# A macaron block on one core: the router judged in attention's loop, later rests of W2, tile rows added on TensorE, and a break in the stores behind the 8th, 16th and 24th

## The chip, the cores and the metric

One core of a Trainium2 chip. The metric is the device time of the whole program in microseconds; the kernel before takes 447.92 us, the median of three runs (447.67 to 450.07).

## What is computed

1,024 tokens of 256 numbers pass three residual steps, each behind a layer norm:

```python
x = x + 0.5 * ffn(layernorm(x))
x = x + attention(layernorm(x))        # gated linear attention, 2 heads of 128, chunks of 64
x = x + 0.5 * ffn(layernorm(x))        # the same weights as the first

def ffn(x):
    shared = silu_and_mul(x @ shared_gate_up.T) @ shared_down.T     # 704 wide
    shared = shared * sigmoid(x @ sgate.T)
    top_w, top_ids = top_k(softmax(x @ gate.T), 4)                  # of 16 experts
    return shared + sum over e of coef[e] * (silu_and_mul(x @ w13[e].T) @ w2[e].T)   # 176 wide
```

In attention a rate f = sigmoid(x Wk) decays the state, the key is 1 - exp(log sigmoid(f)), and the output goes through an RMS norm with a weight (normw) and through Wo.

## The kernel before, in words

The tokens lie in eight tiles of 128 (NT; HT is four of them, a half). An expert layer (f is 0 or 1) has these stages.

*Router and dispatch.* VectorE judges each half of the tokens (`judge`, line 1033), chooses the four experts (`choose`, 1040) and works out places (`places`, 1075), for which TensorE adds ranks over the tokens (`ranks`, 399). GpSimd then stores each token's row four times into a buffer in DRAM named slots, sorted by expert: 32 indirect stores of 128 rows (`dispatch`, 898, the store is line 907). In front of a tile in BREAKS it waits until all earlier stores have landed. A table tells which expert each of 47 tiles of slots (TL) belongs to (`tables`, 1109, and `over_partitions`, 409, on TensorE).

*Shared expert.* 12 units (`unit_in`, `unit_out` on TensorE; `unit` on ScalarE and VectorE), nine of them (FRONT) ahead of the slots and three behind. `shared_sums` (1027) adds the first finished half to the tokens on VectorE at line 1024.

*Slots.* SP loads 47 tiles of slots once the last store has landed. For each, TensorE turns the tile (471), ScalarE copies it and VectorE keeps the residue of that copy (`left`, 1143), since each float product is made of parts: a main part and a rest of both the weights and the data. VectorE multiplies the hidden part (`hidden`, 1122 to 1131) and keeps its rest (`rest`, 1137); ScalarE writes the result and GpSimd stores it by token into rows in DRAM (`results`, 914).

*Weights.* In the first layer SP loads W13 (WR) and W2 (MR) while the dispatch runs. ScalarE copies them to main parts, and VectorE subtracts to get the rests: `part` (1001) with line 1020 for W13 and 1012 for W2's second part, ML, in pieces set by W2_LAST.

*Tail.* SP loads the four rows of each token tile (`WR<-rows` in the trace, 512 KB a tile). The four are added by GpSimd and VectorE (tiles in PAIRED: line 953, then 1173), by VectorE alone (1172, 1173), or by TensorE with an identity (tiles in BY_PE: `rows_summed`, 453, line 459); `combine` (1162) adds them to the tokens. In the first layer `tail` (1183) then normalises tile by tile (`stats`, `scale`), ScalarE makes the rates (`rates`, 700) and copies the turned tiles (`copied`, 708), and attention's keys (line 579) begin on TensorE. SP loads attention's weights behind the rows of tile 3.

*Attention.* A loop over the token tiles on each engine, with the norm of the second expert layer inside. Behind it the second router.

The order of the work is written out by hand on each engine's queue; nothing is moved by a scheduler. The part that sets VectorE's and TensorE's order in an expert layer:

```python
            def ffn(f):                      # VectorE
                choose(f, 1)
                unit(f, 0)
                places(f, 1)
                tiles_of(f)
                unit(f, 1)
                tables(f)
                ...
                shared_sums(f, 1, FRONT)
                slots(f)
                tail(f)
```

## Time and profile before

| what | value |
|---|---|
| median of three runs | 447.92 us (447.67 to 450.07) |
| profiled execution, its own time | 448.59 us |
| span from the first to the last instruction | 446.8 us |
| mean granted TensorE clock | 0.968 of full speed |
| busy: TensorE, VectorE, ScalarE, GpSimd | 404.2, 300.1, 201.8, 188.1 us |

The stages of the profiled execution: norm and router to 22 us, dispatch of the first layer beside the shared units to about 78, slots to 182, tail and norm to 213.7, attention to 266, router to 277, dispatch of the second layer to 323, slots to about 425, the tail to the end. In a row of the timeline the columns are start and duration in us, engine, line, operation, what it writes from what it reads, and how many; in brackets stands the idle time of the engine just before, and what ended it.

### The profile page before, as it was taken

What the parts mean: (1) busy time and instruction counts of PE and PEld (TensorE: products, weight loads), DVE (VectorE), ACT (ScalarE), POOL (GpSimd) and SP (SyncE); (2) the same over time, 40 slices, a digit from 0 to 9 for tenths busy, and PEclk for the clock granted to TensorE, in tenths of its full rate; (3) what the DMA queues carried; (4) which work ended last, traced back from release to release, by engine and by line L of the source; (5) the groups of instructions that cost most, each with busy time, mean ns of one, the idle gap of its engine ahead of it and who ended that gap; (6) DMA issues with size and microseconds to landing.
All of it is one profiled execution on the core that took longest, in us unless ns stands there. A gap on an engine that the chain in (4) does not pass through costs nothing.

```text
span 446.8 us, 8747 instructions
## 1 busy us (share of the span) xinstructions
PE 404.2 (90%) x2239; PEld 325.5 (73%) x2239; DVE 300.1 (67%) x943; ACT 201.8 (45%) x564; POOL 188.1 (42%) x199
## 2 busy tenths in 40 slices
PE   5978993599999999988977989799999999999996
PEld 3644552599999999564557975465579999999954
DVE  5657987277777776287497657545777777777637
ACT  2224563266666666223846643001136666666510
POOL 0074856044454545331054311766504444454532
PEclk9999997599999999989999989889999999999999
DMA  7999951344444442580000009722244444444167
GB/s 246 341 258 387 354 168 67 106 130 137 149 133 150 134 144 75 181 336 2 0 0 1 0 13 372 266 95 103 88 115 137 141 140 138 144 136 150 61 245 262
DMA packets 41023, 68.17 MB, mean 153 GB/s; under 512 B 5072, under 2 KB 32208, under 8 KB 40976
## 3 DMA queue, kind: packets, MB, share of 16 engines
q1 hardware_dynamic: 33392, 45.84, 33.0%
q0 software_dynamic: 7584, 21.77, 13.8%
q8 instruction: 22, 0.36, 0.4%
q14 instruction: 25, 0.20, 0.1%
HBM read 42.42 MB, written 25.17 MB: 151 GB/s over the span
## 4 chain that ended last, share of the span: by engine, by line
PE 64%; DVE 10%; POOL 8%; DMA 8%; issue 5%; ACT 2%; SPq 1%; DVEq 0%; POOLq 0%
POOL slots L907 8%; PE ps L486 7%; PE ps L490 7%; PE ps L487 7%; PE ps L449 5%; PE ps L471 5%; PE ps L426 3%; DMA slots<-XR,pos 3%; DMA WR<-rows 3%; PE ps L431 3%; PE ps L519 3%; PE ps L518 2%; PE ps L497 2%; PE ps L516 2%; PE ps L514 2%
## 5 line engine op out<-in xcount | busy, mean ns | idle before, releaser
L914 POOL DMA_INDIRECT rows<-ar,idx x94 | 90.2, 960 | 118.0 <-ACT ar L762 117.4
L907 POOL DMA_INDIRECT slots<-XR,pos x64 | 69.0, 1079 | 71.4 <-DVE pos L1084 38.1
L486 PE MATMUL ps<-WH,xt 128*128 x188 | 69.1, 369 | 0.4 <-issue 0.4
L487 PE MATMUL ps<-WL,xt 128*128 x188 | 60.9, 325 | 0.0
L449 PE MATMUL ps<-WS,ar 128*128 128x256 f32 (+1 forms) x192 | 48.7, 401 | 8.9 <-DVE ar L996 7.9
L1127 DVE SCALAR_TENSOR_TENSOR ar<-ps,XR,ar 128x112 f32<-128x112 f32 x94 | 31.4, 334 | 37.6 <-ACT ar L756 37.4
L449 PEld LDWEIGHTS ps<-WS,ar 128*128 128x128 f32 (+1 forms) x192 | 37.4, 198 | 25.7 <-issue 13.6
L1143 DVE TENSOR_TENSOR xl<-ps,xt 128x256 fp32r<-128x256 f32 x94 | 39.9, 424 | 22.3 <-ACT xt L751 10.0
L756 ACT ACTIVATE ar<-ps 128x176 f32<-128x176 f32 x94 | 29.9, 318 | 51.7 <-PE ps L490 51.7
L745 ACT ACTIVATE ar<-ps 128x512 f32<-128x512 f32 (+1 forms) x24 | 14.3, 596 | 79.1 <-PE ps L426 70.3
L426 PE MATMUL ps<-XT,WS 128*128 128x512 f32 x96 | 47.8, 621 | 1.8 <-ACT sgt L739 1.0
L471 PE MATMUL ps<-cst,XR 128*128 128x128 f32 x188 | 36.5, 277 | 11.7 <-issue 11.4
L490 PE MATMUL ps<-WH,xl 128*128 x188 | 45.8, 325 | 0.0
L762 ACT ACTIVATE ar<-ps 128x256 f32<-128x256 f32 x94 | 36.1, 385 | 21.3 <-PE ps L519 21.3
L751 ACT ACTIVATE xt<-ps 128x256 fp32r<-128x256 f32 x94 | 35.5, 379 | 19.9 <-PE ps L471 19.8
L1137 DVE TENSOR_TENSOR hl<-ps,hh 128x256 fp32r<-128x256 f32 x94 | 38.9, 414 | 1.2 <-ACT hh L767 1.2
L431 PE MATMUL ps<-XT,WS 128*128 128x512 f32 x80 | 38.8, 608 | 0.0
L767 ACT ACTIVATE hh<-ps 128x256 fp32r<-128x256 f32 x94 | 36.3, 386 | 0.9 <-PE ps L498 0.7
L486 PEld LDWEIGHTS ps<-WH,xt 128*128 128x128 f32 x188 | 35.9, 191 | 0.7 <-issue 0.6
L487 PEld LDWEIGHTS ps<-WL,xt 128*128 128x128 f32 x188 | 36.2, 192 | 0.0
L514 PE MATMUL ps<-MH,hh 112*128 x94 | 34.2, 364 | 0.1
L471 PEld LDWEIGHTS ps<-cst,XR 128*128 128x128 f32 x188 | 24.0, 143 | 12.8 <-issue 11.8
(171 smaller groups left out, 844.9 us busy)
## 6 DMA issues: line engine op xcount, KB each, us to landing
XR<-slots SPq DMA_DIRECT2D x94, 144.0 KB, 2.1
WR<-w SPq DMA_DIRECT2D x8, 1408.0 KB, 17.2
WR<-rows SPq DMA_DIRECT2D x16, 512.0 KB, 6.9
slots<-zeros SPq DMA_DIRECT2D x1, 2304.0 KB, 12.3
MR<-w2r SPq DMA_DIRECT2D x2, 1024.0 KB
MR<-w2m SPq DMA_DIRECT2D x1, 1792.0 KB, 14.1
rows<-ar,idx POOLq DMA_INDIRECT x94, 2.4
X<-x SPq DMA_DIRECT2D x4, 256.0 KB, 5.1
```

Source lines behind the costliest of these rows:

```text
L426: mm = pe.matmul(ps[:, 4 + u % 2, :], WS1[:, k, 2 * j, :], XT[:, k, half(h)], start=k == 0, stop=k == KD - 1)
L431: mm = pe.matmul(ps[:, 6 + u % 2, :], WS1[:, k, 2 * j + 1, :], XT[:, k, half(h)], start=k == 0, stop=k == KD - 1)
L449: mm = pe.matmul(ps[:, 2 * h + i // 2, i % 2 * D:(i % 2 + 1) * D], Hs[u % 2][rows, tok(i)], WS2[rows, j, :], start=first and i % 2 == 0, s ...
L471: mm = pe.transpose(ps[:, i % 2, k * P:(k + 1) * P], xs[i % NX][:, k * P:(k + 1) * P], ident)
L486: pe.matmul(to, token, WH[:, bass.ds(e, 1), k, :].rearrange("p a n -> p (a n)"), start=k == 0, stop=False)
L487: pe.matmul(to, token, WL[:, bass.ds(e, 1), k, :].rearrange("p a n -> p (a n)"), start=False, stop=False)
L490: mm = pe.matmul(to, xl[i % 2][:, k * P:(k + 1) * P], WH[:, bass.ds(e, 1), k, :].rearrange("p a n -> p (a n)"), start=False, stop=k == KD - 1)
L514: pe.matmul(to, hh[i % 2][main, 0:P], of(MH, main), start=True, stop=False)
L907: pool.indirect_dma_start(out=slots_dram[:, :], out_offset=bass.IndirectOffsetOnAxis(ap=pos[:, t, r:r + 1], axis=0), in_=XR[:, t, :], in_o ...
L914: pool.indirect_dma_start(out=rows_dram[:, :], out_offset=bass.IndirectOffsetOnAxis(ap=idx[:, i:i + 1], axis=0), in_=ys[i % NY], in_offset ...
L1137: dve.tensor_tensor(hl[i % 2], ps[:, 6 + i % 2, 0:D], hh[i % 2].bitcast(F32), ALU.subtract).then_inc(s_hl, 1)
L1143: dve.tensor_tensor(xl[i % 2], ps[:, i % 2, 0:D], xt[i % 2].bitcast(F32), ALU.subtract).then_inc(s_xl, 1)
```

## The change

1. **Breaks.** BREAKS goes from (3, 6) to (2, 4, 6): GpSimd waits for all earlier stores behind the 8th, 16th and 24th, before behind the 12th and 24th. Both layers.
2. **Router of the first layer.** `places(0, 0)` goes ahead of the scaling of tiles 4 to 7; `ranks(f, 0)` goes between the two halves of unit 0; on VectorE unit 0 goes ahead of the second `choose`, and the tables go behind unit 3. On TensorE `ranks(f, 1)` and `over_partitions` go one step later among the units.
3. **Rests of W2, shared sums.** The last piece of W2's main part (experts 4 to 15) is cut in two, and ScalarE copies both behind its front units. VectorE subtracts them inside the loop over the slots, ahead of and behind the first `hidden`. The second `shared_sums` goes behind the first `left` in both layers.
4. **Warm products.** `keep_warm(8, 6)` behind the front is issued in the first layer too.
5. **Tile rows.** In the first layer TensorE adds the rows of tiles 2 and 3 (in the second layer still 4 and 5), ahead of the last shared product but one; VectorE's adds (`gather`) are parted from `combine`. ScalarE makes the rates of tiles 2 and 3 ahead of its copies. The load of attention's weights is cut in three, with semaphores of their own: K behind the rows of tile 3, Q behind tile 5, V, Wo and the norm's weight behind tile 7.
6. **Second router.** `judge(1, 0)` and ScalarE's `router(1, 0)` go into attention's loop.

```diff
-W2_LAST = {7: (0, 4), 8: (4, NE)}
+W2_LAST = {7: (0, 4), 8: (4, 10), 9: (10, NE)}
-BREAKS = (3, 6)
+BREAKS = (2, 4, 6)
-BY_PE = (4, 5)
+BY_PE = ((2, 3), (4, 5))
...
                     if f == 0 and t == 3:
-                        sp.dma_start(WA[:, :, :], wkqv).then_inc(s_wa, 16)
+                        sp.dma_start(WA[:, :, 0:D], wkqv[:, :, 0:D]).then_inc(s_wk, 16)
+                    if f == 0 and t == 5:
+                        sp.dma_start(WA[:, :, D:2 * D], wkqv[:, :, D:2 * D]).then_inc(s_wq, 16)
+                    if f == 0 and t == 7:
+                        sp.dma_start(WA[:, :, 2 * D:], wkqv[:, :, 2 * D:]).then_inc(s_wa, 16)
                         sp.dma_start(WO[:, :, :], woT).then_inc(s_wa, 16)
...
-                unit_in(f, 0)
-                ranks(f, 0)
+                unit_in(f, 0, lambda: ranks(f, 0))
...
                 unit_out(f, 0)
+                unit_in(f, 2)
                 ranks(f, 1)
-                unit_in(f, 2)
                 unit_out(f, 1)
+                unit_in(f, 3)
+                unit_out(f, 2)
                 over_partitions(f)
...
-                if f == 1:
-                    keep_warm(8, 6)
+                keep_warm(8, 6)
...
                     unit_in(f, u)
+                    if f == 0 and u == UNITS - 1:
+                        rows_summed(f)
                     unit_out(f, u - 1)
                 unit_out(f, UNITS - 1)
-                rows_summed(f)
+                if f == 1:
+                    rows_summed(f)
...
             def norm(c):
                 rates(c, 0, 2)
-                for q in range(1, 4):
-                    copied(c, 2 * q - 2)
-                    copied(c, 2 * q - 1)
-                    rates(c, 2 * q, 2)
+                rates(c, 2, 2)
+                for t in range(4):
+                    copied(c, t)
+                rates(c, 4, 2)
+                copied(c, 4)
+                copied(c, 5)
+                rates(c, 6, 2)
...
                 for i in range(3, NT + 5):
                     step(i)
-                router(1, 0)
+                    if i == NT + 2:
+                        router(1, 0)
...
                 left(0)
                 e = list(experts_from(0, mybir.EngineType.DVE))
+                shared_sums(f, 1, FRONT)
                 for i in range(TL + 1):
...
                         left(i + 1)
+                    if f == 0 and i == 0:
+                        main(8)
                     if i < TL:
                         hidden(i, e[i])
+                    if f == 0 and i == 0:
+                        main(9)
...
+                    if i == NT + 1:
+                        judge(1, 0)
                 choose(1, 0)
...
             choose(0, 0)
+            places(0, 0)
             for t in range(HT, NT):
                 scale(0, t)
-            places(0, 0)
```

`main(u)` is the piece of `part` that makes W2's main part or rest, now a function of its own on both engines.

VectorE where the slots of the first layer begin, before (ML is W2's rest, WL is W13's, X the tokens, xl the residue of a slot tile):

```order
L996 TENSOR_TENSOR ar<-ps,ar 128x512
L1012 TENSOR_TENSOR ML<-MR,MH 112x512 x6
L1020 TENSOR_TENSOR WL<-WR,WH 128x352 x4
L1024 SCALAR_TENSOR_TENSOR X<-ps,gate,X 128x256 x4
L1143 TENSOR_TENSOR xl<-ps,xt 128x256
L314 TENSOR_LOAD tab
L1143 TENSOR_TENSOR xl<-ps,xt 128x256
L1122 ISA
L1122 SCALAR_TENSOR_TENSOR idx<-XR,valid,spare 128x1
L1127 ISA
L1127 SCALAR_TENSOR_TENSOR ar<-ps,XR,ar 128x112
L1131 SCALAR_TENSOR_TENSOR ar<-ps,XR,ar 128x128
```

The same place with the change, whose lines 1042, 1161, 1020, 1140 to 1149 are 1024, 1143, 1012, 1122 to 1131 of before:

```order
L1161 TENSOR_TENSOR xl<-ps,xt 128x256
L312 TENSOR_LOAD tab
L1042 SCALAR_TENSOR_TENSOR X<-ps,gate,X 128x256 x4
L1161 TENSOR_TENSOR xl<-ps,xt 128x256
L1020 TENSOR_TENSOR ML<-MR,MH 112x512 x3
L1140 ISA
L1140 SCALAR_TENSOR_TENSOR idx<-XR,valid,spare 128x1
L1145 ISA
L1145 SCALAR_TENSOR_TENSOR ar<-ps,XR,ar 128x112
L1149 SCALAR_TENSOR_TENSOR ar<-ps,XR,ar 128x128
L1020 TENSOR_TENSOR ML<-MR,MH 112x512 x3
L1161 TENSOR_TENSOR xl<-ps,xt 128x256
```

Four sums and six subtractions moved from ahead of the first residue to between the first residues and behind the first hidden part.

TensorE behind the slots of the first layer, before (431 and 426 are a unit's first products, 449 its second; 459 adds rows, 389 turns a normalised tile, 579 is a key product):

```order
L431 MATMUL ps<-XT,WS 128x512 x2
L449 MATMUL ps<-WS,ar 128x256 x4
L426 MATMUL ps<-XT,WS 128x512 x2
L449 MATMUL ps<-WS,ar 128x256 x8
L459 MATMUL ps<-WR,cst 128x256 x8
L389 MATMUL ps<-cst,XR 128x128 x8
L579 MATMUL ps<-XT,WR 128x512 x4
```

With the change (435, 428, 453, 462, 391 and 583 in the same order):

```order
L435 MATMUL ps<-XT,WS 128x512 x2
L453 MATMUL ps<-WS,ar 128x256 x4
L428 MATMUL ps<-XT,WS 128x512 x2
L462 MATMUL ps<-WR,cst 128x256 x8
L453 MATMUL ps<-WS,ar 128x256 x8
L391 MATMUL ps<-cst,XR 128x128 x8
L583 MATMUL ps<-XT,WR 128x512 x4
```

The eight products that add rows moved ahead of the last eight of the shared expert, and they read other tiles.

## Rows read from the trace of the kernel before

**Rows 1.** The page: busy DMA by slice (2), chain by line (4), groups (5).

```profile
DMA  7999951344444442580000009722244444444167
...
POOL slots L907 8%; PE ps L486 7%; PE ps L490 7%; PE ps L487 7%; PE ps L449 5%; PE ps L471 5%; PE ps L426 3%; DMA slots<-XR,pos 3%; DMA WR<-rows 3%; PE ps L431 3%; PE ps L519 3%; PE ps L518 2%; PE ps L497 2%; PE ps L516 2%; PE ps L514 2%
...
L449 PE MATMUL ps<-WS,ar 128*128 128x256 f32 (+1 forms) x192 | 48.7, 401 | 8.9 <-DVE ar L996 7.9
...
L431 PE MATMUL ps<-XT,WS 128*128 128x512 f32 x80 | 38.8, 608 | 0.0
```

**Rows 2.** Timeline of GpSimd, dispatch of the first layer.

```profile
22.15 1.11 POOL L907 DMA_INDIRECT slots<-XR,pos  x1 [21.70 <-DVE pos L1084]
...
41.79 0.96 POOL L907 DMA_INDIRECT slots<-XR,pos  x1 [4.61 <-DMA slots<-XR,pos]
...
62.77 0.96 POOL L907 DMA_INDIRECT slots<-XR,pos  x1 [3.47 <-DMA slots<-XR,pos]
...
73.20 2.63 POOL L907 DMA_INDIRECT slots<-XR,pos  x1 [0.30 <-issue]
...
77.40 0.96 POOL L907 DMA_INDIRECT slots<-XR,pos  x1 [0.30 <-issue]
```

**Rows 3.** Timeline of GpSimd, dispatch of the second layer.

```profile
277.12 1.02 POOL L907 DMA_INDIRECT slots<-XR,pos  x1 [16.41 <-DVE pos L1084]
...
310.87 1.01 POOL L907 DMA_INDIRECT slots<-XR,pos  x1 [1.74 <-DMA slots<-XR,pos]
...
318.36 0.96 POOL L907 DMA_INDIRECT slots<-XR,pos  x1 [2.33 <-issue]
...
322.32 0.96 POOL L907 DMA_INDIRECT slots<-XR,pos  x1 [0.30 <-issue]
```

**Rows 4.** Timeline of TensorE's weight loads and of VectorE, the two routers.

```profile
19.07 0.19 PEld L403 LDWEIGHTS ps<-upto,ones 128*128 128x128 f32 x1 [0.46 <-issue]
...
270.57 0.22 DVE L1043 TENSOR_REDUCE t<-ex 128x4 f32<-128x64 f32 x1 [2.10 <-ACT ex L738]
```

**Rows 5.** Timeline of VectorE, end of the first dispatch and first slots.

```profile
69.56 3.70 DVE L1012 TENSOR_TENSOR ML<-MR,MH 112x512 fp32r<-112x512 f32 x6 [0.81 <-ACT MH L788]
...
74.92 1.65 DVE L1024 SCALAR_TENSOR_TENSOR X<-ps,gate,X 128x256 f32<-128x256 f32 x4
...
86.75 0.33 DVE L1127 SCALAR_TENSOR_TENSOR ar<-ps,XR,ar 128x112 f32<-128x112 f32 x1 [1.25 <-ACT ar L756]
...
88.46 0.33 DVE L1127 SCALAR_TENSOR_TENSOR ar<-ps,XR,ar 128x112 f32<-128x112 f32 x1 [0.66 <-ACT ar L756]
```

**Rows 6.** Timeline of TensorE and GpSimd, first slots of both layers.

```profile
82.84 0.66 PE L471 MATMUL ps<-cst,XR 128*128 128x128 f32 x2 [11.43 <-issue]
...
90.89 0.96 POOL L914 DMA_INDIRECT rows<-ar,idx  x1 [12.53 <-ACT ar L762]
...
328.40 0.60 PE L471 MATMUL ps<-cst,XR 128*128 128x128 f32 x4
...
334.91 0.96 POOL L914 DMA_INDIRECT rows<-ar,idx  x1 [11.63 <-ACT ar L762]
```

**Rows 7.** Stretches: length, PE busy, granted clock, DMA share, GB/s.

```profile
82.80:87.30 4.50, 4.16 (x15) 0.50 0.56 155
328.40:332.90 4.50, 4.10 (x27) 1.00 0.43 115
```

**Rows 8.** Timeline of VectorE, TensorE and GpSimd between the first layer and attention.

```profile
189.76 1.53 DVE L1173 TENSOR_TENSOR WR<-WR 128x256 f32<-128x256 f32 x1 [1.07 <-POOL WR L953]
...
195.08 0.42 DVE L1173 TENSOR_TENSOR WR<-WR 128x256 f32<-128x256 f32 x1
...
196.35 5.38 PE L459 MATMUL ps<-WR,cst 128*128 128x256 f32 x16 [0.38 <-DMA WR<-rows]
...
198.81 1.27 POOL L953 TENSOR_TENSOR WR<-WR 128x512 f32<-128x512 f32 x1 [7.80 <-DMA WR<-rows]
...
203.09 0.86 DVE L988 TENSOR_SCALAR XR<-X,mv,rstd 128x256 f32<-128x256 f32 x2 [3.10 <-ACT rstd L706]
```

More of the change, by code:

```diff
@@ L428, in unit_in @@
                 mm.then_inc(s_ug, 1)
+                if between:
+                    between()
                 if not last:
@@ L793, in part, with main @@
                     act.activation(WH[:, e, :, :], WR[:, e, :, :], ACT.Copy).then_inc(s_wh, 1)
+            def main(u):
+                act.wait_ge(s_w2m, 16)
+                some = slice(*W2_LAST[u])
+                act.activation(MH[:, some, :], MR[0:FM, some, :], ACT.Copy).then_inc(s_mh, 1)
             def ffn(f):
@@ L802, in ffn @@
                     if f == 0:
+                        if u == 7:
+                            main(u)
                         part(u)
+                if f == 0:
+                    main(8)
+                    main(9)
                 slots(f)
@@ L999, in unit, with main @@
                 ins.then_inc(s_uh, 1)
+            def main(u):
+                dve.wait_ge(s_mh, list(W2_LAST).index(u) + 1)
+                for e in range(*W2_LAST[u], 2):
+                    two = slice(e, e + 2)
+                    ins = dve.tensor_tensor(ML[:, two, :], MR[0:FM, two, :], MH[:, two, :].bitcast(F32), ALU.subtract)
+                ins.then_inc(s_ml, 1)
             def part(f, u):
@@ L1007, in part @@
                     ins.then_inc(s_rl, 1)
-                if f == 0 and u in W2_LAST:
-                    dve.wait_ge(s_mh, list(W2_LAST).index(u) + 1)
-                    for e in range(*W2_LAST[u], 2):
-                        two = slice(e, e + 2)
-                        ins = dve.tensor_tensor(ML[:, two, :], MR[0:FM, two, :], MH[:, two, :].bitcast(F32), ALU.subtract)
-                    ins.then_inc(s_ml, 1)
+                if f == 0 and u == 7:
+                    main(u)
                 for e in range(*PARTED.get(u, (0, 0))):
@@ L1186, in tail @@
                     unit(f, u)
+                gather(f, 0)
                 if f == 0:
                     added_up(0)
+                    gather(0, 1)
                     combine(0, 1)
@@ L1195, in tail @@
                     added_up(3)
-                    shared(0, 4)
+                    gather(0, 4)
                     scale(1, 2)
                     scale(1, 3)
+                    shared(0, 4)
                     added_up(4)
+                    gather(0, 5)
                     shared(0, 5)
@@ L1202, in tail @@
                     shared(0, 6)
+                    gather(0, 6)
                     scale(1, 4)
@@ L1206, in tail @@
                     shared(0, 7)
+                    gather(0, 7)
                     added_up(7)
@@ L1211, in tail @@
                     combine(1, 0)
+                    gather(1, 1)
                     combine(1, 1)
                     unit(1, UNITS - 1)
-                    combine(1, 2)
-                    combine(1, 3)
+                    for t in range(2, HT):
+                        gather(1, t)
+                        combine(1, t)
                     for t in range(HT, NT):
@@ L1218, in tail @@
                     for t in range(HT, NT):
+                        if t in PAIRED:
+                            gather(1, t)
                         combine(1, t)
@@ L1223, in ffn @@
                     judge(f, 1)
+                unit(f, 0)
                 choose(f, 1)
-                unit(f, 0)
+                unit(f, 1)
                 places(f, 1)
                 tiles_of(f)
-                unit(f, 1)
-                tables(f)
-                for u in range(2, NJ + 1):
+                unit(f, 2)
+                part(f, 2)
+                for u in range(3, NJ + 1):
                     unit(f, u)
+                    if u == 3:
+                        tables(f)
                     part(f, u)
```

46 lines of the change are left out of this document (22 added, 24 removed).

## The prediction

> **What bounds the kernel now.** I read the chain of waits of the page first, then the store queue of GpSimd in both dispatches, then VectorE and TensorE where the slots begin, and last the stretch between the first expert layer and attention. All sums are made against the profiled execution, whose own time is 448.59 us for a span of 446.8; it stands 0.67 above the median of 447.92, so a result "of its own" is turned into a median by taking 0.67 off. A measurement of this kernel can tell some 0.5% from no change, that is 2.2 us either way: 445.7 and 450.2.
>
> In the chain the first line behind the many of TensorE is GpSimd's stores into slots, 8% of the span [rows 1]. The slots begin only when the last of the 32 stores has landed and been read back. A store costs 0.96 and 0.30 of issue, 1.265 in all, and the reader should see three things in the queue [rows 2, 3]: the idle time at the two breaks (4.61 and 3.47 in the first layer, 1.74 in the second, where the other break is alike), one gap of 2.33 near the end (the first layer has its like), and single stores that are stretched to some 2.6 us, in the first layer alone (three, of which one is shown). From the first to the last store the first layer takes 55.25 us: 31 periods are 39.2, the idle time at the breaks less the usual 0.30 each is 7.5, the gap less 0.30 is 2.0, and so 6.5 are left for stretches. By the same count the second layer's 45.20 leave 1.1. The weights load in the first layer's dispatch, where the DMA engines are nearly full to slice 4 of 40 and half full in slice 5 (to 67 us, so until some 61), and the second's has less of them [rows 1].
>
> **1. First dispatch.** The ranks now go between the two products of the first shared unit. Before, their weights were loaded at 19.07, behind all of that unit [rows 4]; now the two products of the unit's second half (0.608 each by the mean of their line [rows 1], 1.2) no longer stand ahead. I take 1.1 off: the first store at 21.05. Three breaks take the place of two. The first still lies under the loads, with eight stores outstanding: 4.61 again. The second, at some 46 to 50, does too, later in them: between the two rows of the first layer, 4.2. The third falls at 62, when the loads end: between 3.47 and 1.74, nearer to the second since that row has no loads, 2.1. Less 0.30 each that is 10.0 against 7.5. The gap stays at 2.0, as it stands in both layers though their breaks cost differently. The stretches are the unknown. Below they are bounded by the second layer, 1.1, and above by today's 6.5; the six subtractions for the rest of W2 and the four shared sums that VectorE now does there [rows 5] move away, and a break ahead of the last eight leaves fewer stores outstanding. Neither row ties a stretch to one of these, so I take the middle, 3.8. Last store: 21.05 + 39.2 + 10.0 + 2.0 + 3.8 = 76.05 against 77.40 [rows 2]: **−1.3** (−4.0 with 1.1, +1.4 with 6.5).
>
> **2. First slots.** Six subtractions of W2's rest (0.617 each, 3.70) and four shared sums (1.65) stood ahead of the slots and were done at 76.6 [rows 5], 6 us ahead of the first turn [rows 6]: they cost nothing there. Now VectorE issues the shared sums behind the first slot's residue, three subtractions ahead of the first hidden part and three behind it: 1.65 + 1.85 + 1.85 = 5.35 us in its own queue. Behind them wait the first gate product, the next residues, and TensorE, which needs both. VectorE's idle time there, 1.25 and 0.66, takes up 1.9 of it [rows 5]; the copies on ScalarE that go ahead of the subtractions lie in the wait for the slots. What is left is 5.35 − 1.9: **+3.4**. Behind the start the loop is TensorE's, whose products of a slot (lines 486, 490, 487) come next in the chain with 7% each [rows 1], so nothing of this is regained. Below, a start in which only one piece of 1.85 comes to count: the first result store came 8.05 us behind the first turn in this layer and 6.51 in the second [rows 6], with TensorE's granted clock at 0.50 of its full level, 1.2 GHz, against 1.00 [rows 7]; a slow TensorE may leave VectorE more room than the two idle times show. The keep-warm products now issued in the first layer too come right behind the front, some 10 us before the first slot, in which TensorE does nothing: I count no gain for them.
>
> **3. Between the layers.** Before, TensorE summed the rows of tiles 4 and 5 ahead of turning normalised tiles: it waited for tile 4's rows and was busy from 196.35 for 5.38. ScalarE's rates stood behind, and VectorE waited 3.10 at 203.09 for them [rows 8]. Now tiles 2 and 3, whose rows land earlier, are summed ahead of the last shared product, and the rates of tiles 2 and 3 go ahead of the copies on ScalarE. SP's loads of Q, V and WO are moved behind rows of tiles 5 and 7, so the rows of the last tiles also come earlier; nobody needs these weights before the keys. The wait of 3.10 goes, and I leave 0.3 for short waits in its place: −2.8. VectorE's amount of work is the same: two gathers go to TensorE and two come back. But the gather of tile 4 now comes at about 197.5, when GpSimd adds the rows of tile 6 (1.27 at 198.81 before, and earlier by what SP no longer loads ahead of them). A gather's second add took 1.53 beside GpSimd's adds and 0.42 alone [rows 8], so 1.1 more; with the first add slightly touched 1.2 in all. Net **−1.6** (−2.8 if they don't meet, −0.3 if each of its two adds waits out one of GpSimd's of 1.27). The Trainium skill, SBUF — State Buffer, section Who interferes with whom, says that a VectorE instruction with two inputs in SBUF contends with a GpSimd instruction that reads SBUF, and that the one that issues first holds the shared port for its whole instruction: both adds are of that kind, and by this rule the end of −0.3 would hold and the sum be 1.3 more (rival D). The row shows one wait of 1.1, not two in a row, so I keep the one.
>
> **4. Second dispatch and slots.** The router's first half is judged inside attention's loop, and the wait of 2.10 for ScalarE's exponentials ahead of the first choice [rows 4] goes; 0.2 stays for the instructions that are put in. The first store comes 1.9 earlier, and a third break of 1.74 less 0.30 takes 1.4 back: the last store 0.5 earlier, at 321.85. Before, the first turn followed the last store by 5.44 in the first layer (77.40 to 82.84) and by 6.08 in the second, where TensorE's front came last [rows 3, 6]. TensorE waited 7.9 in all for VectorE's part of shared units [rows 1]; that part now goes ahead of the choice, and the second shared sums no longer stand there, so the front ends earlier and 5.44 holds: first turn at 327.3, 1.1 earlier. But TensorE then stands idle for some 7 us, as in the first layer, and should begin at half the clock: 8.05 − 6.51 = 1.54 later. The shared sums in VectorE's queue (1.65) are covered by 1.25 of its wait, 0.4 is left. −1.1 + 1.54 + 0.4 = **+0.8** (−1.1 with the clock kept and the sums covered, +1.5 if the store comes no earlier).
>
> **Sum.** −1.3 + 3.4 − 1.6 + 0.8 = +1.3: 449.9 of its own, a median of **449.2**.
>
> **The rivals.**
> A. *Clean stores* (faster). The stretches come from stores piling up, three breaks end that as in the second layer: −4.0; tile 4's gather misses GpSimd: −2.8; the clock half kept, −0.1. With +3.4 that is −3.5: 445.1, a median of 444.4. For it: the second layer with the same code has 1.1 of stretches. Against: its load is another.
> B. *The break is paid and nothing is bought* (slower). In the first layer the stretches stay at 6.5, whatever lies between: last store at 78.75, +1.4, sum +4.0, a median of 451.9. It decides from a last store behind 77.0, where the first term is −0.4 and the sum 2.2. For it: the stretch that is shown came when only five stores had gone out since the last break, all of whose forerunners had landed [rows 2].
> C. *The rests are hidden* (the change of order does nothing). TensorE at half clock leaves room, one piece of 1.85 counts: −0.2, a median of 447.7.
> D. *Both adds of the gather wait for GpSimd.* Each add of 1.27 us there is waited out: 2.5 in place of 1.2, sum +2.6, a median of 450.5. By the row, one add waited 1.1; no row shows two in a row. For it also stands the rule of the Trainium skill's page SBUF — State Buffer, section Who interferes with whom, that is told above.
>
> **How the numbers follow.** Forecast 0.45, A 0.21, B 0.17, C 0.11, D 0.06. The forecast's own range is 447.6 to 450.9. The range of all leaves out half of A at the low end and about half of B at the high end, 444.4 to 452.2. Faster: most of A and a little of C's lower side, 0.21. Slower: B, most of D and a fifth of the forecast, 0.31. Same: 0.48.
>
> **What would show it.** First store near 21.05; idle of about 4.6, 4.2 and 2.1 at the breaks; last store of the first layer near 76. VectorE's subtractions inside the first slots, with the first result store 11.4 us behind the first turn. Row sums on TensorE ahead of 196, and no wait of 3 us for rates; a gather beside GpSimd's add that takes over a microsecond more. First store of the second layer near 275.2; TensorE idle ahead of its slots with the clock at 0.50. The prediction is wrong if the first layer's last store moves by more than 3 us, or if the first result follows the first turn by less than 9.5 us.

## The result, and the profile after

The changed kernel takes 458.51 us, the median of ten runs (456.05 to 461.53), against 450.21 for the kernel before on the same chip: ratio 1.0178, 95% interval 1.0136 to 1.0221, some 8 us slower. Measured a second time on another chip the ratio was 1.0210 (1.0166 to 1.0254). The forecast of 449.2 and its range of 444.4 to 452.2 are both missed. The profiled execution of the change took 461.82, 3.3 above the median, so its stages add up to more than the 8 us. Of the experiments below one, a1, has its profile from a disturbed execution; only its first layer is used.

Cut at the marks of the prediction, in us (the last column is what the prediction's terms gave for each stage):

| stage | before | change | change, 2nd profile | expected |
|---|---|---|---|---|
| start to first store of layer 1 | 22.15 | 19.97 | 20.18 | 21.05 |
| first to last store | 55.25 | 58.69 | 59.45 | 55.0 |
| last store to first turn | 5.44 | 5.41 | 5.40 | 5.44 |
| first turn to first result store | 8.05 | 11.29 | 11.11 | 11.45 |
| first to last result store | 91.21 | 91.18 | 91.19 | 91.2 |
| last result store to second half's keys | 31.66 | 32.17 | 30.22 | 30.1 |
| those keys to first store of layer 2 | 63.36 | 64.84 | 64.71 | 61.5 |
| first to last store | 45.20 | 48.65 | 48.65 | 46.6 |
| last store to first turn | 6.08 | 5.18 | 5.18 | 5.44 |
| first turn to first result store | 6.51 | 8.63 | 8.61 | 8.45 |
| first to last result store | 90.96 | 91.03 | 91.03 | 91.0 |
| last result store to the end | 20.92 | 22.99 | 22.90 | 20.9 |

GpSimd's timeline of the change, dispatch of the first layer:

```profile
19.97 1.11 POOL L922 DMA_INDIRECT slots<-XR,pos  x1 [19.52 <-DVE pos L1102]
...
35.47 0.96 POOL L922 DMA_INDIRECT slots<-XR,pos  x1 [5.50 <-DMA slots<-XR,pos]
...
51.73 2.85 POOL L922 DMA_INDIRECT slots<-XR,pos  x1 [5.73 <-DMA slots<-XR,pos]
...
63.12 2.91 POOL L922 DMA_INDIRECT slots<-XR,pos  x1 [0.30 <-issue]
...
67.77 0.96 POOL L922 DMA_INDIRECT slots<-XR,pos  x1 [1.75 <-DMA slots<-XR,pos]
...
78.66 0.96 POOL L922 DMA_INDIRECT slots<-XR,pos  x1 [0.30 <-issue]
```

Against [rows 2] the first store comes 2.18 earlier, and the last 1.26 later. The breaks idle for 12.98 in place of 8.08: the two that lie under the loads cost more than either of before, the third only 1.75. Half of what the first store gains is the one profile of before: in a1, h24 and h50, which have the first router of the kernel before, it comes at 21.15 to 21.24, not at 22.15. The second layer, where the third break idles 1.73, the second 2.24, and one store is long:

```profile
283.55 1.02 POOL L922 DMA_INDIRECT slots<-XR,pos  x1 [17.81 <-DVE pos L1102]
...
307.70 0.96 POOL L922 DMA_INDIRECT slots<-XR,pos  x1 [2.24 <-DMA slots<-XR,pos]
308.96 2.65 POOL L922 DMA_INDIRECT slots<-XR,pos  x1 [0.30 <-issue]
...
321.28 0.96 POOL L922 DMA_INDIRECT slots<-XR,pos  x1 [1.73 <-DMA slots<-XR,pos]
...
332.20 0.96 POOL L922 DMA_INDIRECT slots<-XR,pos  x1 [0.30 <-issue]
```

The second store behind the second break takes 2.65. VectorE's timeline shows what stands beside it, a train of subtractions of two tiles in SBUF that begins 0.44 earlier and ends 0.4 ahead of the store:

```profile
308.52 2.69 DVE L1038 TENSOR_TENSOR WL<-WR,WH 128x352 fp32r<-128x352 f32 x6
```

The first slots of the first layer, VectorE's and GpSimd's timelines, which answer to [rows 5, 6]:

```profile
86.17 1.66 DVE L1042 SCALAR_TENSOR_TENSOR X<-ps,gate,X 128x256 f32<-128x256 f32 x4 [0.49 <-issue]
...
88.07 1.89 DVE L1020 TENSOR_TENSOR ML<-MR,MH 112x512 fp32r<-112x512 f32 x3
...
90.51 1.89 DVE L1020 TENSOR_TENSOR ML<-MR,MH 112x512 fp32r<-112x512 f32 x3
...
95.36 0.96 POOL L929 DMA_INDIRECT rows<-ar,idx  x1 [15.75 <-ACT ar L771]
```

All three pieces lie in the start, which takes 3.24 longer. Between the layers VectorE's wait of 3.10 [rows 8] is gone, but a scaling takes 3.59 for two where it takes 0.7 to 0.9 elsewhere, and GpSimd's adds of tiles 6 and 7 begin in the moment before it. The gather's second add right ahead of it took its usual 0.42 in this profile:

```profile
202.03 0.42 DVE L1192 TENSOR_TENSOR WR<-WR 128x256 f32<-128x256 f32 x1
202.50 3.59 DVE L1003 TENSOR_SCALAR XR<-X,mv,rstd 128x256 f32<-128x256 f32 x2
...
202.37 2.57 POOL L968 TENSOR_TENSOR WR<-WR 128x512 f32<-128x512 f32 x2 [7.17 <-DMA WR<-rows]
```

The granted clock of stretches of the change (columns as in [rows 7]): the first slots, the end of attention, and the first slots of the second layer.

```profile
84.00:88.50 4.50, 4.13 (x15) 0.50 0.58 158
262.00:267.50 5.50, 4.69 (x36) 1.00 0.00 1
268.00:278.00 10.00, 10.00 (x37) 0.50 0.40 128
...
337.40:342.00 4.60, 4.28 (x16) 0.50 0.55 150
```

The second layer's slots now start at 0.50 (1.2 GHz) where they started at 1.00 (2.4 GHz) [rows 7]; TensorE had done nothing for 9 us. At the end of attention it had been busy for 4.69 of 5.50 us before the clock fell.

Last, GpSimd's adds in the last tail wait 7.95 for rows; in the kernel before one wait of 5.6 stood there.

```profile
453.88 2.48 POOL L968 TENSOR_TENSOR WR<-WR 128x512 f32<-128x512 f32 x2 [7.95 <-DMA WR<-rows]
```

### The profile page after: what moved, and what is told of

It reads as the page before. It is cut to its first block, busy times and chain, and to the rows that moved or that the text cites. A ratio compares the mean times of both kernels' runs of the same rounds, so it can differ in the third digit from the quotient of the medians.

```text
span 460.0 us, 8767 instructions
## 1 busy us (share of the span) xinstructions
PE 410.8 (89%) x2247; PEld 329.9 (72%) x2247; DVE 302.2 (66%) x943; ACT 202.7 (44%) x565; POOL 188.3 (41%) x199
## 4 chain that ended last, share of the span: by engine, by line
PE 64%; DVE 10%; issue 8%; DMA 8%; POOL 7%; ACT 2%; SPq 1%; DVEq 0%; POOLq 0%; ACTq 0%
PE ps L493 7%; PE ps L489 7%; PE ps L490 7%; POOL slots L922 6%; PE ps L474 5%; PE ps L583 4%; DMA WR<-rows 3%; PE ps L453 3%; PE ps L428 3%; PE ps L435 3%; PE ps L522 2%; PE ps L500 2%; PE ps L521 2%; PE ps L517 2%; PE ps L519 2%
## 5 line engine op out<-in xcount | busy, mean ns | idle before, releaser
L489 PE MATMUL ps<-WH,xt 128*128 x188 | 70.3, 375 | 0.0
L490 PE MATMUL ps<-WL,xt 128*128 x188 | 62.1, 332 | 0.0
L474 PE MATMUL ps<-cst,XR 128*128 128x128 f32 x188 | 37.8, 284 | 24.2 <-issue 23.5
L428 PE MATMUL ps<-XT,WS 128*128 128x512 f32 x96 | 46.9, 612 | 1.0 <-ACT sgt L748 1.0
L493 PE MATMUL ps<-WH,xl 128*128 x188 | 47.2, 333 | 0.0
L453 PE MATMUL ps<-WS,ar 128*128 128x256 f32 (+1 forms) x192 | 45.8, 383 | 1.0 <-DVE ar L1011 0.8
L453 PEld LDWEIGHTS ps<-WS,ar 128*128 128x128 f32 (+1 forms) x192 | 35.6, 189 | 15.4 <-issue 7.6
L435 PE MATMUL ps<-XT,WS 128*128 128x512 f32 x80 | 37.7, 593 | 0.0
L493 PEld LDWEIGHTS ps<-WH,xl 128*128 128x128 f32 x188 | 34.1, 195 | 0.3 <-DVE xl L1161 0.3
```

What stands on the lines that cost most here:

```text
L428: mm = pe.matmul(ps[:, 4 + u % 2, :], WS1[:, k, 2 * j, :], XT[:, k, half(h)], start=k == 0, stop=k == KD - 1)
L435: mm = pe.matmul(ps[:, 6 + u % 2, :], WS1[:, k, 2 * j + 1, :], XT[:, k, half(h)], start=k == 0, stop=k == KD - 1)
L453: mm = pe.matmul(ps[:, 2 * h + i // 2, i % 2 * D:(i % 2 + 1) * D], Hs[u % 2][rows, tok(i)], WS2[rows, j, :], start=first and i % 2 == 0, s ...
L474: mm = pe.transpose(ps[:, i % 2, k * P:(k + 1) * P], xs[i % NX][:, k * P:(k + 1) * P], ident)
L489: pe.matmul(to, token, WH[:, bass.ds(e, 1), k, :].rearrange("p a n -> p (a n)"), start=k == 0, stop=False)
L490: pe.matmul(to, token, WL[:, bass.ds(e, 1), k, :].rearrange("p a n -> p (a n)"), start=False, stop=False)
```

## The experiments

Each ran beside the kernel before on one chip. Numbers in the text are taken from the profile of each, cut as in the table above: a dispatch goes from the first to the last store, a start from the first turn to the first result store, "to keys" from the last result store to the second half's keys, "to store" from there to the second layer's first store. "Stretches" are, as in the prediction, what a dispatch has left when 31 periods, the breaks and the gap are taken off. Each profile is a single execution.

| kernel | dispatch 1 | start 1 | to keys | to store | dispatch 2 | start 2 | last tail | ratio, interval |
|---|---|---|---|---|---|---|---|---|
| before | 55.25 | 8.05 | 31.66 | 63.36 | 45.20 | 6.51 | 20.92 | 1 |
| change, again | 59.45 | 11.11 | 30.22 | 64.71 | 48.65 | 8.61 | 22.90 | 1.0210 (1.0166–1.0254) |
| r1, two breaks | 56.37 | 11.10 | 32.30 | 64.64 | 46.39 | 8.17 | 22.98 | 1.0101 (1.0045–1.0158) |
| b, two breaks in layer 2 | 61.27 | 11.12 | 30.82 | 64.59 | 46.38 | 8.00 | 23.52 | 1.0114 (1.0068–1.0160) |
| a1, before + three breaks | 58.28 | 7.72 | – | – | – | – | – | 1.0131 (1.0073–1.0188) |
| r2, rests back | 61.08 | 8.18 | 30.54 | 64.64 | 48.66 | 8.59 | 22.97 | 1.0203 (1.0151–1.0256) |
| c3, r1 and r2 | 54.91 | 8.15 | 30.64 | 64.61 | 46.39 | 8.02 | 23.34 | 1.0014 (0.9976–1.0051) |
| c2, first router alone | 55.82 | 7.76 | 31.82 | 65.28 | 46.04 | 8.73 | 22.79 | 1.0082 (1.0048–1.0115) |
| r3, tail back | 58.50 | 11.11 | 31.92 | 60.37 | 50.11 | 7.97 | 22.95 | 1.0268 (1.0230–1.0305) |
| r4, second router back | 58.84 | 11.11 | 31.65 | 62.06 | 49.78 | 8.92 | 22.81 | 1.0289 (1.0245–1.0333) |
| f, sums ahead of scaling | 59.18 | 11.20 | 31.49 | 60.33 | 50.12 | 7.94 | 22.74 | 1.0202 (1.0144–1.0260) |
| g, GpSimd waits | 57.01 | 11.11 | 29.12 | 60.61 | 50.11 | 8.64 | 22.78 | 1.0185 (1.0144–1.0227) |
| e, warm products | 59.46 | 11.29 | 29.97 | 64.54 | 48.62 | 8.11 | 21.06 | 1.0181 (1.0121–1.0241) |
| h24 | 57.21 | 9.07 | 31.96 | 66.44 | 46.20 | 6.66 | 22.75 | 1.0127 (1.0081–1.0173) |
| h50 | 57.79 | 6.72 | 34.07 | 61.95 | 46.22 | 6.61 | 20.89 | 1.0018 (0.9975–1.0061) |
| z, combined | 61.16 | 8.14 | 29.07 | 60.69 | 46.21 | 6.67 | 20.92 | 0.9873 (0.9828–0.9919) |

**The change again.** 

> The change itself, unaltered, beside the other kernels of this call on one chip. Every theory: the ratio of 1.018 to the kernel before again, within its interval; the start-up of the first slots 11.2 us, the last tail 23.0, the fetch of 16 KB among its rows.

 So it came. The tail between the layers was faster this time (30.22): the scaling took 1.63, not 3.59, though the gather's second add ahead of it now took 1.52.

```profile
203.23 1.52 DVE L1192 TENSOR_TENSOR WR<-WR 128x256 f32<-128x256 f32 x1
204.79 1.63 DVE L1003 TENSOR_SCALAR XR<-X,mv,rstd 128x256 f32<-128x256 f32 x2
...
203.21 2.67 POOL L968 TENSOR_TENSOR WR<-WR 128x512 f32<-128x512 f32 x2 [6.83 <-DMA WR<-rows]
```

**Theory 1: the breaks are paid and buy nothing.** The change with two breaks:

```diff
-BREAKS = (2, 4, 6)
+BREAKS = (3, 6)
```

> The change with one part undone: two breaks (behind the 12th and 24th store) in place of three. Theory 1 (the breaks are paid and not repaid): in the first layer the idle time at the breaks falls from 12.98 to some 8 us and the stretches stay near 5.5, so the last store there comes at some 74 in place of 78.66; in the second layer the dispatch gets 1.4 us shorter or more. Together 5 to 7 us less than the change's 458.5, ratio to the kernel before about 1.005. Rival (the breaks buy clean stores): stretches grow by as much as the break saved, and the time moves by less than 2 us.

Ratio 1.0101, some 3.5 us less than the change in its first measurement and 4.9 less than in its second; less than the 5 to 7 expected. Dispatch 1 is 2.3 shorter, not 4 to 5: the breaks idled 8.10, and the stretches grew to 7.6, so a part of the rival holds. The other way round, the kernel before with three breaks (the same line, reversed):

> The kernel before with one part of the change: three breaks in place of two. Theory 1: the first layer's breaks cost some 12 us of idle time in place of 8 and its stretches stay between 5 and 6.5, the second layer's dispatch gets 1.4 us longer; behind the last store nothing changes. 4 to 6 us slower than the kernel before, ratio 1.008 to 1.014. Rival (the breaks buy clean stores where the rests of W2 stand beside them): the stretches fall to 3 us or less, 1 to 2 us slower, ratio 1.002 to 1.005.

Ratio 1.0131, 5.9 us slower, as theory 1 said; the breaks idle for 12.95, the stretches are 5.0, and dispatch 1 is 3.0 longer. Two breaks in the second layer alone:

```diff
-                        if t in BREAKS:
+                        if t in (BREAKS, (3, 6))[f]:
```

> The change with two breaks again in the second layer alone. Theory 1: the second dispatch, 48.7 us from first to last store, gets 2 us shorter (1.4 for the break, the rest a stretch that fell behind the second break), the first layer keeps its breaks at 5.5, 5.5 and 1.8: ratio 1.014 to 1.016, so that the first layer's part of the three breaks is the larger. Rival (the third break in the second layer is the larger part): ratio 1.010 or less.

1.0114, near the rival's 1.010: the second layer holds more of the loss than I expected. Its dispatch is 2.3 shorter, where theory 1 gave 2; the first layer's profile here happened to be long (61.27). This kernel and r1 differ in the first layer's breaks alone, and 1.0114 against 1.0101 is no difference that the times can show; what the first layer's third break costs is seen in the profiles, whose first dispatches average 59.2 us with three breaks (ten of them) and 56.9 with two (seven).

**The first router alone.** With the rests, the second router, the tail and the breaks all as before, the first router's and the units' new order and eight warm products are left (the edits of c3, r3 and r4 together).

> The kernel before with the new order of the first router and of the units, and the 8 warm products, alone; breaks, rests of W2, tail between the layers and second router are undone. Theory: the first store comes at 20.0 in place of 22.1 and the first layer's last store 1 to 2 us earlier than 77.4; its start-up is 8.1; from the last result store to the second half's keys 31.7; the second layer's front ends early, its start-up is 8 in place of 6.5 at half the clock, and the last tail keeps the change's 23.0. Sum: within 2 us of the kernel before. Rival (the units' new order costs by itself): 3 us slower or more.

The stages came as expected: first store at 20.52, last at 76.34, start 7.76, keys after 31.82, second start 8.73, last tail 22.79. The sum did not: 1.0082, 3.7 us slower, the rival's size. The second start and the tail took 4.1 us together, where I had 3.6, against some 2 gained, and I left out the way to the second layer's first store, 1.9 longer with the clock low. So the new order of units, with the eight warm products, is enough to bring the second layer's start to half the clock, and the last tail its two microseconds.

**Theory 2: the rests are paid at the start.**

```diff
-                shared_sums(f, 1, FRONT)
                 for i in range(TL + 1):
...
-                    if f == 0 and i == 0:
-                        main(8)
...
-                    if f == 0 and i == 0:
-                        main(9)
...
                     part(f, u)
+                if f == 0:
+                    main(8)
+                    main(9)
+                shared_sums(f, 1, FRONT)
                 slots(f)
```

> The change with one part undone: the last rests of W2 and the second shared sums on VectorE stand ahead of the slots again. Theory 2 (they are paid in full at the start of the slots): from the first turn to the first result store 8.1 us in place of 11.3 in the first layer and some 0.5 to 1 less in the second, the slots not earlier or later: 3 to 4 us less than the change, ratio about 1.010. Rival (in their old place they stretch the stores): the first layer's last store comes 2 us later or more than in the change, and the gain is under 2 us.

The start falls by 3.1 to 8.18, but the last store comes at 80.88, 2.2 later, with stretches of 7.4: the rival. The time does not move. With two breaks as well (both edits):

> The change with two parts undone: two breaks, and the rests of W2 and the second shared sums ahead of the slots. Theory (with two breaks the moved rests bought nothing, since the last store came at 76.3 with the rests inside the slots as well as ahead of them): last store of the first layer 76 to 77, start-up 7.8 to 8.2, so 3 us less than with the breaks alone undone, ratio 1.003. Rival (the rests stretch the stores in their old place with two breaks as well): last store at 78.5 or later, ratio 1.010 as with the breaks alone undone.

Last store at 74.90, start 8.15, ratio 1.0014: the theory. So the price of the moved rests is the 3.2 at the start; whether the stores give some of it back can't be told from the stretches. Over the profiles with the rests in the slots (change twice, r1, r3, r4, b, e, f, g) these are 4.1 to 7.6, with the rests ahead of them (before, a1, c2, c3, r2, h24, h50, z) 4.2 to 11.4; the averages, 5.8 and 6.7, lie closer than either group's own spread.

**Theories 3 and 4: tail and second router, undone.** For r3, TensorE's row sums, VectorE's and ScalarE's order and the place of the loads between the layers are those of before; for r4:

```diff
-                    if i == NT + 2:
-                        router(1, 0)
+                router(1, 0)
...
-                    if i == NT + 1:
-                        judge(1, 0)
+                judge(1, 0)
```

> The change with one part undone: in the first layer TensorE adds the rows of tiles 4 and 5 behind the shared products as before, VectorE's and ScalarE's order and the place of the weight loads between the layers are as before. Theory 3 (a scaling of VectorE, 3.59 for two in place of 0.72, is held by GpSimd's adds and eats the wait that went): the scaling takes 0.7 again, the wait of about 3 us for the rates is back, and the time moves by less than 1 us, from the last result store of the first layer to the second half's keys 31.7 us as in the kernel before, 32.2 in the change. Rival (my prediction's term of -1.6 holds and the profile's execution hid it): 1.6 us slower than the change.

> The change with one part undone: the second router's first half is judged behind attention's loop again, on VectorE and ScalarE. Theory 4 (the early judging thins TensorE's work in the loop's end, and its granted clock stays at 0.50 there for 10 us in place of 3.5): the stretch with the clock at 0.50 at the end of attention is 4 us or shorter, and from the second half's keys to the first store of the second dispatch it takes 63.4 us or less, against 64.8 in the change: 1 to 3 us less. Rival A (the low clock there is one execution's, not the order's): nothing but the wait of 2.1 for ScalarE's exponentials comes back, 0 to 2 us slower. Rival B: both, no difference beyond 1 us.

r3: the wait is back (3.65) and the scaling is 0.73, as theory 3 said; 31.92 to the keys. r4: the stretch at half the clock is gone at the end of attention, but in r3 it is gone too, with the judging still in the loop, as in f, g and z. So the low clock there doesn't follow from the early judging: rival A. Where the clock holds, the way to the first store is 60.3 to 60.7 with the judging in the loop (r3, f, g, z) and 62.0 without (r4, h50): some 1.5 gained. Both kernels were slower than the change, by 0.6 to 1.1% against its two measurements, though their profiles are not; so by the times the new tail and the early judging seem each worth some microseconds to the change, and where these come from is not shown. An early second dispatch gives some of its lead back: its stores come under W13's loads, and its first break costs 4.43 (r3) and 2.76 (r4), and 4.3 in f and g, in place of 1.8 to 2.1.

**What holds the scaling.** First, the shared sums were put between GpSimd's start and the scaling:

```diff
                     gather(0, 4)
+                    for t in range(HT, NT):
+                        shared(0, t)
                     scale(1, 2)
                     scale(1, 3)
-                    shared(0, 4)
...
-                    shared(0, 5)
...
-                    shared(0, 6)
...
-                    shared(0, 7)
```

> The change with the four shared sums of the later half put between the rows of tile 4 and the scaling of tiles 2 and 3 on VectorE, so that the scaling no longer lies beside GpSimd's adds of tiles 6 and 7. Theory 3: the scaling takes 0.7 in place of 3.59, and from the last result store to the second half's keys it takes some 30 to 31 us in place of 32.2: 1 to 2 us less than the change. Rival (GpSimd's adds then hold another VectorE instruction for as long): 32 us or more, no gain.

31.49, between the change's 32.17 and 30.22: the scaling still took 1.78. GpSimd's timeline shows why: behind its adds it goes straight on to the memsets of attention, which ran from 205.97 to 207.22 in f, beside the scaling at 205.72. The plainest case is h24, where the adds had ended when the scaling began, and only the memsets were left:

```profile
203.20 1.41 DVE L987 TENSOR_SCALAR XR<-X,mv,rstd 128x256 f32<-128x256 f32 x2 [1.54 <-ACT rstd L705]
...
200.65 2.49 POOL L952 TENSOR_TENSOR WR<-WR 128x512 f32<-128x512 f32 x2 [7.97 <-DMA WR<-rows]
203.07 0.81 POOL L921 MEMSET WR<- 128x256 f32 x3
```

So it is the whole train of GpSimd that holds a scaling, adds and memsets; in the change it lasted from 202.37 to 206.13, and the scaling from 202.50 to 206.09. Then GpSimd was made to wait:

```diff
                 for t in PAIRED:
+                    if f == 0 and t == 6:
+                        pool.wait_ge(s_xn, NT + HT)
                     pool.wait_ge(s_row[t], 16 * (f + 1))
```

> The change with one wait put in: between the layers GpSimd adds the rows of tile 6 only when VectorE has scaled tile 3. Theory 3 (the scaling is held by GpSimd's adds that began before it): the scaling of tiles 2 and 3 takes 0.73 in place of 3.59, and from the last result store to the second half's keys it takes 30 to 30.5 us in place of 32.2; 2 us less than the change. Rival (another VectorE instruction is held instead, or tile 6's sum comes too late): 31.5 us or more.

VectorE's and GpSimd's timelines of this kernel:

```profile
201.13 0.74 DVE L1005 TENSOR_SCALAR XR<-X,mv,rstd 128x256 f32<-128x256 f32 x2
...
201.94 2.67 POOL L970 TENSOR_TENSOR WR<-WR 128x512 f32<-128x512 f32 x2 [8.13 <-DVE XR L1005]
```

The scaling takes 0.74 and the keys follow after 29.12, 3.05 and 1.10 less than in the change's two profiles. The ratio of 1.0185 lies between the change's two, so the gain is shown in the profile and not by the times.

**Theories 5 and 6: the clock at the start of the slots, and a fetch among the rows.**

```diff
-                keep_warm(8, 6)
+                keep_warm(64 if f == 0 else 44, 6)
```

> The change, with 64 warm products in place of 8 behind TensorE's front in the first layer and 44 in the second; they only fill TensorE's idle time ahead of the slots. Theory 5 (the idle TensorE begins the slots at half the clock, and that costs both layers): the granted clock at the first turn is 1.00, the start-up falls from 11.3 to some 10 us in the first layer and from 8.6 to 6.5 to 7 in the second. Theory 6 (the change made TensorE's program longer, so that a fetch of its instructions falls among the tile rows of the last tail and holds one DMA engine back): the fetch of 16 KB now at 444.1, 7 us behind the last result store, moves away from the rows, and the time from the last result store to the end falls from 23.0 to 21 us. Together 4 to 6 us less than the change. Rival to 6: the two microseconds stay at 23.0 though the fetch moved. Rival to 5: the start-up is VectorE's and stays.

The last tail falls to 21.06 and the fetch is gone from it. The start of the first layer stays at 11.29 though the clock is 1.00: VectorE sets it, the rival to 5. In the second layer the clock fell behind the first turn, 8.11. No gain in sum: the last store fell late and the 64 products ended only as the slots came, which put the first turn at 86.33. To test both by themselves, the kernel before got more warm products, in the first layer only:

```diff
-                if f == 1:
-                    keep_warm(8, 6)
+                keep_warm(8 if f == 1 else 24, 6)
```

and the same with 50.

> The kernel before with 24 warm products behind TensorE's front in the first layer, in 11 us in which TensorE is idle; nothing else changes but the length of TensorE's program. Theory 6: the fetch of 16 KB that came 15.8 us behind the last result store moves to some 7 to 11 us behind it, among the landing rows of the last tail, and the last tail takes 22.5 to 23.3 us in place of 20.9: 2 us slower, ratio 1.004. Rival (the two microseconds of the last tail come from another part of the change): the tail stays at 20.9 to 21.3.

> The same with 50 warm products. Theory 6: the fetch moves to the start of the last tail or ahead of it, and the tail takes 20.9 to 21.3 us. Theory 5, first layer: the first turn finds the clock at 1.00 in place of 0.50 and the start-up falls from 8.05 to some 6.5: ratio 0.996 to 1.000. Rival: the start-up stays at 8.

The DMA queues in the stretch in which the rows of the last tail are loaded, h24 and then h50 (q8 and q14 carry instructions):

```profile
q1 hardware_dynamic: 1671, 4.65, 89.4%
q8 instruction: 1, 0.02, 0.4%
q14 instruction: 1, 0.01, 0.1%
```

```profile
q1 hardware_dynamic: 1564, 4.58, 94.0%
q14 instruction: 1, 0.01, 0.1%
```

and GpSimd's last adds, h24:

```profile
448.06 2.84 POOL L952 TENSOR_TENSOR WR<-WR 128x512 f32<-128x512 f32 x2 [7.98 <-DMA WR<-rows]
```

h50:

```profile
441.59 2.50 POOL L952 TENSOR_TENSOR WR<-WR 128x512 f32<-128x512 f32 x2 [5.61 <-DMA WR<-rows]
```

Theory 6 holds: 24 products in an idle stretch 360 us earlier bring one packet of instructions among the rows and 1.83 us into the last tail; 26 more take both out again. In all profiles the same is seen: where a packet of 16 KB comes 6.7 to 7.1 us behind the last result store (the change twice, r1, r2, r3, r4, b, c2, c3, f, g, h24), the tail takes 22.7 to 23.5 us, where none does (before, e, h50, z) 20.9 to 21.1. In h50 the clock at the first turn is 1.00 and the start takes 6.72 in place of 8.05: theory 5 for the first layer, where VectorE has no rests to do. Its ratio (1.0018) shows no gain; in its profile the dispatch (57.79) and the tail between the layers (34.07) were long. The ratio of h24, 1.0127, is more than 1.83 us explain: its start was 9.07, and its stretch to the first store of the second layer 66.44 with the clock low. That part is open.

**A version that beats both.** Two breaks, the rests back, GpSimd's wait, 50 and 34 warm products (the edits above together).

> The change with two breaks, the rests of W2 and the second shared sums ahead of the slots, GpSimd's wait ahead of tile 6, and 50 and 34 warm products ahead of the slots. If theories 1 to 6 hold: last store of the first layer at 76.5, its start-up 7 to 8, keys 30 to 30.5 behind the last result store, the second layer's start-up 7 to 8, the last tail 21: 2 to 4 us less than the kernel before, ratio 0.991 to 0.996. Rival (the gains are taken back by the clock or by the stores): ratio 1.000 or more.

444.15 us (442.00 to 448.63), ratio 0.9873, interval 0.9828 to 0.9919. In its profile the second layer starts in 6.67 at the full clock, the last tail takes 20.92, and the keys follow after 29.07; the 50 products did not help the first start (8.14, with the clock at 0.50 after 4.8 us of idle), its dispatch was a bad one (stretches 11.4, one store of 5.65 beside ten subtractions), and the sum still lies below. The granted clock at its second start:

```profile
327.30:331.80 4.50, 3.99 (x25) 1.00 0.54 151
```

## Why the prediction was wrong, step by step

**First dispatch (−1.3 expected, +1.2 and +2.2 measured at the first turn).** This step failed, in the price of the breaks: "eight stores outstanding: 4.61 again" and 4.2 were 5.50 and 5.73. I took a break's price from the place of two single rows under the loads. What it is can be read from the landings: a break idles until the store just ahead of it has landed. In the change the 8th store landed 6.2 us and the 16th 5.9 us after its issue, in r1 the 12th 5.3 us; behind the loads the 24th took 2.4 in a1. Every profile with three breaks has 5.5 to 6.3 and 5.3 to 5.7 for the first two; with two breaks the first costs 4.6 to 4.9 and the second 3.0 to 5.1, so the 3.47 that I leaned on was one draw of many. What sets these landing times under the loads is not shown. The third break was cheaper than taken (1.75 for 2.1). The stretches stayed at 5.4 where I took 3.8, the middle of two rows; the row to ask was VectorE's. In all profiles every store of more than 1.2 us overlaps subtractions with both inputs in SBUF, though most stores that overlap some are not stretched. Rival B put the last store at 78.75, and it came at 78.66, but that is luck: B kept the stretches at 6.5 and the breaks at 10.0, and they were 5.4 and, counted the same way, 12.1. The first store gained 2.2, twice the 1.1; against the other profiles of that router it is 1.2.

**First slots (+3.4, measured +3.2 and +3.1).** Right, with the start 11.29 for 11.45 expected and VectorE in the order foreseen. Rival C falls. What the move was to buy, shorter stretches in the first dispatch, did not come: with two breaks, putting the pieces back saves 3.9 us (1.0101 to 1.0014), with three nothing that the times can show (1.0203).

**Between the layers (−1.6, measured +0.5 and −1.4).** The wait went as predicted. In the second profile and in r1 the gather's second add also waited as predicted (1.52 and 1.43 for 0.42); in the first it just missed GpSimd's adds. What the term left out is the scaling behind it, which is held by GpSimd's adds and memsets for as long as they overlap it: 3.59 and 1.63 in the change, 0.73 in e, where the rows came late, and 0.74 in g. Over the eight profiles with this tail the keys come after 30.0 to 32.3 us, 30.7 in the middle and so some 0.9 less than before: the −1.4 is a near hit by luck. Rival D had the mechanism for the add, and not the scaling. The Trainium skill, SBUF — State Buffer, section Who interferes with whom, lists tensor_scalar among the operations that can take both ports, and says that the other engine is then fully blocked and that issue order decides; these rows agree.

**Second dispatch and slots (+0.8; from the keys to the first result store 121.15 became 127.30 and 127.15, +6.1).** This step failed most. Some of its single prices held: 1.5 for the early judging where the clock holds, 1.73 for the third break. The start of 8.63 is near the 8.45 taken, but with other parts: half the clock cost 2.1 and not 1.54 (over all profiles but a1's this start takes 6.5 to 6.7 where the clock is 1.00 and 7.9 to 8.9 where it is low), and the 0.4 for the shared sums isn't there (r2, without them, 8.59). Two things were missing. The dispatch grew by 3.45 where 1.4 was taken: 2.3 of it is the third break (r1 and b, without it, 46.4), which also made the second dearer, 2.24 for 1.74; the rest is that the row of before, 45.20, was a lucky one, as every other profile with two breaks has 46.0 to 46.4 and, like the change, one store of some 2 us or more beside subtractions. And the clock at the end of attention was low for 10 us in place of 3.5 in this profile, which took back the 1.5 and 1.4 more. The runs show that this low clock comes and goes between kernels (seven profiles of the new order have it, four don't); what decides it stays open.

**Not in the sum: the last tail, +2.1.** The sum has no term for the last tail: that it stays at 20.9 was taken without a reason. One packet of instructions, 0.99 us long, fell among the last rows at 444.10. In the records of landings fifteen of sixteen parts of a tile arrive every 1.27 us, and the last part comes 1.5 us behind them from tile 2 on and 2.9 for tile 6; how a packet of 0.99 makes so much of it is not shown.

Neither of the two signs that were to prove the prediction wrong appeared (the last store moved by 1.3 and 2.2, not 3, and the first result came after 11.3): they watched the first layer, and 8.3 of the profile's 13.2 us lie behind the second half's keys. By the times, which are surer than single profiles, the change falls into three parts. The new order of units with the warm products costs 3.7 us (c2), with the second start and the fetch in it. The new tail and the second router, put on top, bring it to 0.6 (c3), so they gain some 3, near the 1.6 and 1.9 forecast for them. Breaks and moved rests make the other 7 to 9 us: the breaks alone 3.5 to 5.9 (r1, a1), the rests 3.9 once there are two breaks, and nothing while there are three. Each of these figures is uncertain by 2 us or so.

## What to carry to other kernels

A wait that is put into a queue is priced by how long the last store ahead of it needs to land, and moving it moves that price; before counting on cleaner work behind it, look at what stands beside each long instruction on the other engines. When an engine is freed of a wait, list what it will now meet: here VectorE's scaling met GpSimd's adds and memsets, and TensorE met an idle stretch of 9 us and then half its clock. A single profile is one draw: two of the rows that the forecast leaned on were not what other runs of the same code show. Work that is taken off one stretch is only gained if the stretch that receives it has room.

## What the hardware showed that was not expected

A fetch of 16 KB of instructions cost 1.8 to 2 us where it fell among a chain of large loads, and 24 products more, some 360 us earlier, were enough to move it there. The Trainium skill, Runtime: NRT & Kernel Launch, section Instruction fetch mechanics, says that instructions come in blocks of 16 KB by the sequencer's own DMA queue and that crossing a block is mostly hidden; the packet's size agrees, and here its cost was not hidden, 22.75 against 20.89 us in h24 and h50. An indirect store of GpSimd, 0.96 us alone, took up to 5.65 beside VectorE's subtractions with both inputs in SBUF. And VectorE's scaling, 0.73 for two alone, took 1.41 beside nothing but GpSimd's memsets (h24).
